# First depth of Q and K projected in its rows, maxima 8 ahead, last down product token-major: an attention and mixture-of-experts block on eight cores

## The edit

Depth 0 of Q and K is projected straight into its rows: the weights' columns are spread, each three times, over a cleared 128-column tile, so that the product has the rows of QX and KX; ScalarE writes a signed, rounded copy with the shift row in its bias (lift), and VectorE adds it to the product. The other depths are projected later (LATE), while the first maxima run: ScalarE reads each bank twice, GpSimd makes the remainder, and SyncE and ScalarE's queue lay the rows. The order of the pairs over slots and depths is such that pairs 0 and 1 need depth 0 alone. The 32 zero products ahead of the loop go, those in the first steps begin at step 0, and two are added to each late step. Maxima run 8 entries ahead instead of 10; the output is turned in step 5 of 8 instead of 3. The casts of the expert weights stand in the loop, their loads are later. Routing of the second group is one expert step earlier. The last down product has tokens on partitions, and the sum of the other experts is added by a product with the identity.

```diff
-ROW_GROUPS = [(0, 1), (1, 2), (2, 4)]
-
-AHEAD = 10
-TURN_AFTER = 2
-IDLE_FIRST, IDLE_STEP, IDLE_MORE = 32, 6, 3
+SIGNS = 4
+ROW_GROUPS = [(1, 2), (2, 4)]
+
+AHEAD = 8
+TURN_AFTER = 0
+IDLE_STEP, IDLE_MORE = 6, 3
+IDLE_FROM = 0
+LATE_AT = [1, 2, 3, 5, 6]
+TURN_OUT = 5
 IDLE_UNTIL = 8
 IDLE_COLS = 256
 UNITS = 2 * GT
 LAG = 2
 PBUF = 4
+IDLE_AGAIN, IDLE_LAST = ENTRIES - AHEAD - LAG, 2
...
-    return 2 * (quad % 2), 2 * (quad // 2) + odd
+    return (0, 2, 2, 0)[pair % 4], pair // 2
...
+LATE = [("q", 0), ("k", 0), ("k", 1), ("v", 0), ("v", 1)]
+LATE_PARTS = 3
...
+        FIRST = [(QX[:, 0, :], psO[:, :], 0, 0), (KX[:, 0, 0:BANK], psM[:, :], 1, 0), (KX[:, 0, BANK:S], wide[1][:, 0:BANK], 1, 1)]
+
+        def late_bank(j):
+            return (psO, psM, psO, psO, psM)[j]
+
+        def parts_of(i, part):
+
+            kind, half = LATE[i]
+            return q_parts[:, part, :] if kind == "q" else k_parts[:, part, half * BANK:(half + 1) * BANK]
+
+        def signs(kind):
+
+            first = 0 if kind == "q" else 2
+            return signs_sb[:, first:first + 1], signs_sb[:, first + 1:first + 2]
...
+            sp.wait_ge(kx_cleared, 1)
+            sp.wait_ge(q_cleared, 1)
+            for t in Q_TERMS:
+                lay_q(sp, 0, t)
             for pg in range(PGS):
                 load_shift(pg)
-                if pg < NX - WBUF:
-                    e = WBUF + pg
+                if pg == 0:
+                    for t in K_TERMS:
+                        if K_PART[t] == 1:
+                            lay_k(sp, 0, t)
+                    for t in Q_TERMS:
+                        lay_q(sp, 1, t)
+                if pg == 1:
+                    for t in K_TERMS:
+                        lay_k(sp, 1, t)
+                if pg == 2:
+                    for e in range(2, WBUF):
+                        load_expert(e)
...
+            def low_part(i):
+
+                pool.wait_ge(part_high, i + 1)
+                pool.wait_ge(late_read, i + 1)
+                nc.gpsimd.tensor_tensor(parts_of(i, 1), late_x[:, i, :], parts_of(i, 0).bitcast(F32), ALU.subtract).then_inc(part_low, 1)
...
-                half, which = ((0, 1), (1, 1), (0, 0))[i]
-                pe.wait_ge(wqkv_in[which], 16)
+                _, target, which, half = FIRST[i]
                 pe.wait_ge(x_in[half], 16)
-                nc.tensor.matmul(SPLITS[i][1], wqkv_sb[:, which * E:(which + 1) * E], xT_sb[:, half * BANK:(half + 1) * BANK],
+                nc.tensor.matmul(target, w_rows_sb[:, which, :], xT_sb[:, half * BANK:(half + 1) * BANK],
                                  start=True, stop=True).then_inc(projected, 1)
 
-            for i in range(len(SPLITS)):
+            for i in range(len(FIRST)):
+                pe.wait_ge(rows_spread, FIRST[i][2] + 1)
                 project(i)
...
-                tile, half = divmod(v, 2)
+                half, tile = divmod(v, GT)
                 slot, at = slot_of(pair)
                 for i, (first, last) in enumerate(ROW_GROUPS):
-                    if (g, v) == (0, 0) and slot == 0 and at == first:
+                    if (g, v) == (0, 0) and pair % 2 == 0 and at == first:
                         pe.wait_ge(k_rows_in[i], TERMS * 16)
                         pe.wait_ge(q_rows_in[i], TERMS * 16)
-                if m == 1:
-                    pe.wait_ge(part_low, 2)
-                if m == 2:
-                    pe.wait_ge(v_kept, 2)
+                if pg == 0 and tile == 0:
+                    pe.wait_ge(first_laid, 2 + half)
...
+                elif n >= IDLE_AGAIN:
+                    idle_products(IDLE_LAST, psO[:, pg % 2 * P:(pg % 2 + 1) * P], adds=True)
...
+            def project_late(j):
+
+                kind, half = LATE[j]
+                if late_bank(j) is psM:
+                    take_misc(late_read, j + 1)
+                else:
+                    pe.wait_ge(*((late_read, 1 if j == 2 else j) if j > 0 else (first_laid, 1)))
+                if kind == "v":
+                    pe.wait_ge(v_in, 16)
+                    pe.wait_ge(x_in[half], 16)
+                    tiles = KEY_TILES // 2
+                    for u in range(tiles):
+                        token = (half * tiles + u) * P
+                        last = nc.tensor.matmul(late_bank(j)[:, u * P:(u + 1) * P], xT_sb[:, token:token + P], w_v_sb[:, :], start=True, stop=True)
+                else:
+                    last = nc.tensor.matmul(late_bank(j)[:, :], w_qk_sb[:, 0 if kind == "q" else 1, :],
+                                            xT_sb[:, half * BANK:(half + 1) * BANK], start=True, stop=True)
+                last.then_inc(late_projected, 1)
...
+            def last_down():
+
+                f = STEPS - 1
+                pe.wait_ge(h_done, f + 1)
+                pe.wait_ge(up_used, f)
+                pe.wait_ge(out_copied, PGS)
+                for t in range(GT):
+                    for blk in range(BLOCKS):
+                        nc.tensor.matmul(y_turned_in[1][t], hT[:, f % HBUF, blk, t * P:(t + 1) * P], w2_sb[:, f % NX, blk, :], start=(blk == 0), stop=False)
+                pe.wait_ge(y_copied, 2)
+                for t in range(GT):
+                    nc.tensor.matmul(y_turned_in[1][t], yT_sb[:, t * P:(t + 1) * P], ident[:, :], start=False, stop=True).then_inc(y_turned, 1)
...
-            idle_products(IDLE_FIRST, psO[:, 0:G])
...
             for n in range(-AHEAD, ENTRIES + LAG):
                 if 0 <= n < ENTRIES:
                     score(n)
                 if n + AHEAD < ENTRIES:
                     score_max(n + AHEAD)
-                if n < LAG:
+                if n + AHEAD in LATE_AT:
+                    project_late(LATE_AT.index(n + AHEAD))
+                if n == IDLE_FROM:
+                    pe.wait_ge(zero_ready, 1)
+                    pe.wait_ge(late_read, len(LATE))
+                if IDLE_FROM <= n < LAG:
                     idle_products(IDLE_STEP, psO[:, 0:G])
...
-                if n > PER_QUAD and n % PER_QUAD == LAG + 1 and n < ENTRIES:
+                if n > PER_QUAD and n % PER_QUAD == TURN_OUT and n < ENTRIES:
...
+                if f == 6:
+                    route(1)
                 if f < STEPS:
                     up(f)
-                if f == 6:
-                    route(1)
                 if f == 1:
                     project_out(1)
                 if f >= DLAG:
                     down(f - DLAG)
-                if f == NX:
+                if f == NX - 1:
                     turn_shares(1)
                 if f == NX + 5:
-                    turn_y(0)
-            turn_y(1)
+                    turn_y()
+            last_down()
...
+            act.dma_start(w_qk_sb[:, :, :].rearrange("p k c -> p (k c)"), w_qkv[:, 0:2 * E]).then_inc(qk_in, 16)
+            act.dma_start(signs_sb[:, :], head_rows).then_inc(signs_in, 16)
+            act.wait_ge(zero_ready, 1)
+            nc.scalar.activation(unread[:, :], zero_sb[:, 0:1], ACT.Identity)
+            act.wait_ge(weights_cleared, 1)
+            act.wait_ge(qk_in, 16)
+            for which in range(2):
+                rows = w_rows_sb[:, which, :].rearrange("p (s r) -> p s r", r=STRIDE)
+                nc.scalar.copy(rows[:, :, 0:TERMS], w_qk_sb[:, which, 0:SLOTS * D].unsqueeze(2)
+                               .to_broadcast([P, SLOTS * D, TERMS])).then_inc(rows_spread, 1)
+
+            def lift_first(i):
+
+                if i == 0:
+                    act.wait_ge(signs_in, 16)
                 act.wait_ge(projected, i + 1)
-                nc.scalar.copy(parts[:, 0, :], source).then_inc(part_high, 1)
-
-            def keep_v(half):
-                tiles = KEY_TILES // 2
-                act.wait_ge(v_projected, (half + 1) * tiles)
-                act.wait_ge(vx_ready, 1)
-                nc.scalar.copy(VX[:, half * tiles:(half + 1) * tiles, :, 0:D],
-                               wide[1][:, half * BANK:(half + 1) * BANK].rearrange("p (u h d) -> p u h d", u=tiles, d=D)).then_inc(v_kept, 1)
+                scale, bias = signs("q" if i == 0 else "k")
+                nc.scalar.activation(lift[:, i, :], FIRST[i][1], ACT.Identity, scale=scale, bias=bias).then_inc(lifted, 1)
...
+            def read_late(j):
+
+                kind, half = LATE[j]
+                act.wait_ge(late_projected, j + 1)
+                if kind == "v":
+                    tiles = KEY_TILES // 2
+                    act.wait_ge(vx_ready, 1)
+                    nc.scalar.copy(VX[:, half * tiles:(half + 1) * tiles, :, 0:D],
+                                   late_bank(j)[:, :].rearrange("p (u h d) -> p u h d", u=tiles, d=D)).then_inc(late_read, 1)
+                else:
+                    nc.scalar.copy(parts_of(j, 0), late_bank(j)[:, :]).then_inc(part_high, 1)
+                    nc.scalar.copy(late_x[:, j, :], late_bank(j)[:, :]).then_inc(late_read, 1)
...
+            for i in range(len(FIRST)):
+                lift_first(i)
             for n in range(-AHEAD, ENTRIES):
```

(138 more changed lines are left out.)

31 lines of the change are left out of this document (13 added, 18 removed).

## The computation

```python
# x is (4, 1024, 128); 16 heads of 8; 8 experts of 256, the best 2 taken
qkv = einsum('bse,ef->bsf', x, w_qkv)              # then q, k, v per head
attn = softmax(einsum('bhsd,bhtd->bhst', q, k) / sqrt(8), axis=-1)
out = einsum('bhst,bhtd->bhsd', attn, v)           # heads joined
x = layernorm(x + einsum('bse,ef->bsf', out, w_out))
probs = softmax(einsum('bsh,eh->bse', x, router_w))
weights, indices = top_k(probs, 2)
weights = weights / (weights.sum(-1) + 1e-6)
gate, up = split(einsum('bsh,ehi->bsei', x, w13))
y = einsum('bsei,eih->bseh', silu(gate) * up, w2)
x = layernorm(x + (take(y, indices) * weights).sum(axis=2))
```

## Baseline

| | before |
|---|---|
| median of three runs | 166.57 us (166.35 to 170.23) |
| profiled execution, its time | 167.66 us |
| its span (slowest core) | 165.6 us |
| PE busy | 151.0 us (91%) |
| DVE busy | 119.8 us (72%), of it 77.4 us in 64 maxima of 1222 ns |
| ACT busy | 95.8 us (58%), of it 65.6 us in 64 exponentials of 1025 ns |
| from 60 to 104 us | PE 43.77, DVE 41.19, ACT 35.38 of 44.00 us |
| granted clock, mean of the cores | 0.987 to 0.996 |

### Profiler output for the unedited kernel

The page is one execution under the profiler, slowest core; times in us unless marked ns, Lnnn a source line. Parts: engine busy times, 40 slices in busy tenths (PEclk is TensorE's granted clock), DMA queues, the critical chain, the costliest instruction groups (busy, mean ns, idle before and its releaser), DMA issues.

```text
span 165.6 us, 4461 instructions; the slowest of 8 cores (162.5 to 165.6 us)
## 1 busy us (share of the span) xinstructions
PE 151.0 (91%) x1874; PEld 106.2 (64%) x1874; DVE 119.8 (72%) x215; ACT 95.8 (58%) x142; POOL 24.4 (15%) x36
## 2 busy tenths in 40 slices
PE   0699799999999999999999999999999999979950
PEld 0258455656666566565665666666799999969930
DVE  4130699988899999999999899805069779158753
ACT  3137000588889787788887967999752464222100
POOL 8919600032033000000000000110001100001000
PEclk9999999999999999999999999999999999999998
DMA  4699695233120000000000000000150000710000
GB/s 96 171 284 226 155 192 117 65 96 95 21 79 6 0 6 0 4 0 4 4 0 4 0 4 0 4 6 0 31 229 0 4 2 2 201 52 4 0 32 32
DMA packets 6675, 9.25 MB, mean 56 GB/s; under 512 B 1104, under 2 KB 4016, under 8 KB 6656
## 3 DMA queue, kind: packets, MB, share of 16 engines
q1 hardware_dynamic: 6560, 8.77, 20.1%
q0 software_dynamic: 96, 0.20, 0.5%
HBM read 6.30 MB, written 0.28 MB: 40 GB/s over the span
## 4 chain that ended last, share of the span: by engine, by line
PE 70%; DMA 11%; issue 8%; ACT 5%; DVE 2%; POOL 1%; SPq 1%; POOLq 0%; DVEq 0%
PE psO L477 21%; PE wide L459 14%; PE wide L440 11%; PE psO L413 7%; DMA share_in<-share_scratch 4%; DMA xT_sb<-xT 3%; ACT probs L662 3%; PE wide L575 3%; PE wide L577 2%; PE wide L576 2%; DMA QX<-q_parts 2%; PE wide L609 2%; PE psM L493 2%; PE psM L499 2%; PE wide L400 1%
## 5 line engine op out<-in xcount | busy, mean ns | idle before, releaser
L768 DVE TENSOR_REDUCE maxima<-wide 128x2 f32<-128x1024 f32 x64 | 77.4, 1222 | 11.0 <-PE wide L440 10.2
L662 ACT ACTIVATE probs<-wide 128x1024 f32<-128x1024 f32 x64 | 65.6, 1025 | 17.1 <-PE wide L459 15.8
L477 PE MATMUL psO<-probs,VX 128*32 128x128 f32 x1024 | 41.0, 278 | 0.3
L440 PE MATMUL wide<-KX,QX 32*128 32x512 f32 x128 | 31.4, 486 | 1.5 <-DMA QX<-q_parts 1.1
L477 PEld LDWEIGHTS psO<-probs,VX 128*32 128x32 f32 x1024 | 24.2, 109 | 13.2 <-issue 10.7
L459 PE MATMUL wide<-QX,KX 32*128 32x256 f32 x256 | 32.1, 328 | 0.0
L459 PEld LDWEIGHTS wide<-QX,KX 32*128 32x128 f32 x256 | 18.9, 183 | 11.1 <-issue 9.1
L730 ACT ACTIVATE silu_sb<-wide 128x512 f32<-128x512 f32 x16 | 9.6, 599 | 20.1 <-PE wide L577 16.3
L575 PE MATMUL wide<-x1T_hi,w_hi 128*128 128x256 f32 x64 | 20.3, 317 | 0.0
L577 PE MATMUL wide<-x1T_hi,w_lo 128*128 128x256 f32 x64 | 18.0, 281 | 0.0
L576 PE MATMUL wide<-x1T_lo,w_hi 128*128 128x256 f32 x64 | 18.0, 281 | 0.0
(11 more groups left out here) (92 smaller groups left out, 107.4 us busy)
## 6 DMA issues: line engine op xcount, KB each, us to landing
w_in<-w SPq DMA_DIRECT2D x8, 256.0 KB, 4.0
share_in<-share_scratch SPq DMA_DIRECT2D x2, 768.0 KB, 6.6
w_sb<-w SPq DMA_DIRECT2D x8, 128.0 KB, 4.8
KX<-k_parts SPq DMA_DIRECT2D x6, 128.0 KB, 3.9
KX<-k_parts SPq DMA_DIRECT2D x3, 256.0 KB, 3.8
xT_sb<-xT SPq DMA_DIRECT2D x2, 256.0 KB, 4.1
share_in<-share_scratch SPq DMA_DIRECT2D x2, 256.0 KB, 4.9
QX<-q_parts SPq DMA_DIRECT2D x3, 128.0 KB, 4.0
```

The costliest lines, as they stand in the source:

```text
L440: last = nc.tensor.matmul(target[:, head * BANK:(head + 1) * BANK], QX[rows, at, token:token + P], KX[rows, at, half * BANK:(half + 1) * B ...
L477: last = nc.tensor.matmul(psO[at:at + VCOLS, pg % 2 * P:(pg % 2 + 1) * P], VX[:, j * KT + k, 2 * pair + head, :], probs[:, n % PBUF, head ...
L662: nc.scalar.activation(probs[:, n % PBUF].rearrange("p h t -> p (h t)"), wide[buffer_of("scores", n)][:, :], ACT.Exp, scale=SCALE).then_in ...
L768: nc.vector.tensor_reduce(maxima[:, pg % 2, half, :, tile], wide[buffer_of("maxima", m)][:, :].rearrange("p (h k) -> p h k", h=2), AX_X, A ...
```

## Expected

It took a DMA chain to bound the head, TensorE and VectorE together the loop: 166.6 - 9 (head and loop) - 2.3 (shares) - 1.2 (tail) = 154.1, plus 0.9 for unseen waits: 155.0 us, range 151.5 to 159.5.

## Timing with the edit

Change in run time: -4.6%.

| | before | after |
|---|---|---|
| median | 166.57 us | 158.78 us (158.60 to 159.34) |
| ratio | | 0.9544, 95% interval 0.9503 to 0.9586 |
| profiled execution, its time | 167.66 us | 158.76 us |
| span of the slowest core | 165.6 us | 156.9 us |
| granted clock of the cores | 0.987 to 0.996 | 0.993 to 0.996 |

Executions in which a whole die ran slower at a lower granted clock are left out of the ratios and of the medians of the experiments, so the ratio 0.9544 is not exactly 158.78 / 166.57.

What follows compares the result with a forecast made beforehand.

Steps and rivals of the forecast that it cites:

- The head and the loop: From the start to the last loop step: earlier first exponential less what is given back, together 9 us faster.
- the clock would fall: In the loop: TensorE, half idle until 18 us, drops to 1.2 GHz for 18 steps, about 180 us; slower given 0.03.
- when the first maximum starts: In the head: after X and weights at about 4 us, three projections, lift and addition, first product near 8 us.
- Eight maxima and the first exponential: In the head: eight maxima instead of ten take 9.8 us, first exponential near 18 us, 12 us earlier.
- Given back in the first steps: First loop steps: K's second-depth rows may hold maximum 8 for 1.5 us; weights' casts and copies on ScalarE cost about 1 us.
- The output turned in step 5: In the loop: turning the output in step 5 may return 1 us.
- Late steps: In the loop: two maxima moved in cost 0.6 us; two zero products per late step add up to 1.2 us.
- The shares: Behind the loop: asking for second-group shares one expert step earlier takes about 2.3 us of a 4.37 us DMA wait.
- The last down product: At the end: written token-major, it needs no copy and transposes after it, so statistics come 1 us earlier.
- the shorter root: At the end, after the last statistics: a shorter root saves 0.2 us.
- waits unseen: Whole kernel: an allowance of 0.9 us added to the sum for waits not foreseen.

## Looking back

### Why the prediction had the direction right and the gain too large

The forecast was 155.0 us from 166.6, a gain of 11.6; measured were 158.78 us and 7.8. The head and the loop were put at -9 and the part behind them at -3.5.

**The main cause of the gain is the first depth of Q and K made in its rows without DMA.** With the head of before put back alone (rows laid by DMA, the old order of pairs, the 32 zero products, the weights' casts ahead of the loop), and all else of the change kept, the kernel took 165.67 us, so the head is 6.9 of the 7.8 us. Its first product of maxima waited again for the DMA of Q's rows, until 18.09 us; in the changed kernel it starts at 10.05, and the first exponential at 19.98 us instead of 30.10. That the clock would fall after the opening zero products were taken out, as feared, did not happen: in the profiled execution the granted clock is 0.993 to 0.996 on every core.

**Step that failed first: when the first maximum starts.** The forecast took the row "2.05 PE L400 MATMUL ... x2" of before as two projections of 1.03 us. It is one. The cast that waits for the first half of K begins just after 4.08 + 2.05 = 6.13:

```profile
6.16 0.59 ACT L645 CAST k_parts<-wide 128x512 fp32r<-128x512 f32 x1 [4.13 <-PE wide L400]
```

So the product of one 128x512 bank stands in the trace as two instructions, of 1.06 us or more each there. The terms of the forecast, 4.08 + 3 x 1.03 + 0.59 + 0.7, are 8.46 us, which it called near 8. The first product came at 10.05. Spreading the weights' columns, a step that the sum did not have, starts TensorE at 4.67 instead of 4.08. Q and the first half of K, the only two projections that the first product needs, take until 8.45, that is 3.78 us instead of 3.09. The lift took 0.78 instead of 0.59, and the hand-overs 0.1. The first exponential is so 2.0 us later than forecast. "FP8 and Floating Point Precision", TensorE Precision Notes, in the Trainium skill says that true FP32 takes 4 passes through the array. The trace shows two records for one such product and does not tell the passes apart. The rows of the three projections last 2.07, 1.91 and 1.20 us, and a product of the same shape at 10.71 us 1.13, although the granted clock of that stretch is recorded as 1.00. "TensorE: Matmul & The Clock Gate", What's actually happening, in the Trainium skill says that an idle array is at 1.2 GHz by default and activity releases the throttle. The falling durations agree, the recorded clock does not show it, and no run here tests it.

**Eight maxima and the first exponential: right.** From 10.05 to 19.98 is 9.93 us; 9.8 was forecast.

**Given back in the first steps: less than feared.** The rows of K's second depth held TensorE for 0.90 us, and from exponential 0 to 8 the lead over the kernel before fell from 10.12 to 9.11 us; 2.5 us had been set aside for this and the work crowded onto ScalarE.

**The output turned in step 5: a gain of 1 us was forecast against the kernel before, and none came.** Eight steps took 76.79 - 65.76 = 11.03 us on ScalarE's exponentials against 10.90 before, and from exponential 8 to 54 both kernels took 64.0 us. Its use is inside the changed kernel. With step 3 put back the kernel took 163.47 us, since the turned output and the router then meet on the one shared PSUM bank, TensorE waits 0.56 us, and behind that wait the clock halves on three of eight cores. The cores that kept their clock were about 1 us slower than with step 5.

**Late steps: cost right in kind, too small in the sum.** Two maxima moved into the loop and the zero products were put at 0.6 + 1.2 = 1.8 us. From exponential 54 to the first gate product the lead fell from 9.13 to 6.81, so 2.3 us. Without the zero products the kernel took 157.41 us: they cost 1.4 us and held no clock. The other 0.9 is the two maxima.

**The shares: the failed step behind the loop.** VectorE's wait of 4.37 us was taken as the path, and 2.3 us of it counted as gain. But TensorE makes gate and up products four steps ahead of the down products, and stood still for only 1.1 us of that wait. With the shares put back one step later the kernel took 159.80 us, 1.0 more, with VectorE waiting 4.3 us and TensorE 1.0. "Perfetto Trace Analysis", Optimization Strategies, in the Trainium skill says to optimize the engines that block the path "When the matmul engine is idle waiting for other engines to finish their work". That test, put to the row of TensorE, gives 1.1 us here, and the run 1.0.

**The last down product: a gain put too high.** It was taken to free the copy and the transposes, 1 us, with 0.2 for the shorter root. Put back feature-major, the kernel took 159.45 us, so it is worth 0.7. The sum of the other experts still has to be copied and added by a product with the identity, which starts at 150.96 us behind the last products. The shorter root gives its 0.2: in the traces 0.58 us instead of 0.79 lie between VectorE's first step of it and the normalized output.

The whole, in us (minus is faster; step 5 and the late steps as read from the traces, the shares and the last down product from runs):

| term | forecast | measured |
|---|---|---|
| first exponential | -12 | -10.1 |
| first steps | +2.5 | +1.0 |
| output in step 5 | -1 | 0 |
| two maxima, late zero products | +1.8 | +2.3 |
| shares one step earlier | -2.3 | -1.0 |
| last down product | -1 | -0.7 |
| shorter root | -0.2 | -0.2 |
| waits unseen | +0.9 | not seen |
| together | -11.3 (-11.6 with the head and the loop rounded up to -9) | -8.7 |

The -8.7 is the difference of the two profiled executions; between the medians it is -7.8.

By the runs in which one part was put back alone: head -6.9, shares -1.0, last down -0.7, late zeros +1.4, together -7.2 of the measured -7.8. The missing -0.6 is what fewer maxima ahead, step 5, the shorter root and the order of the steps leave together. It was not run apart, and it is about as small as what the comparisons across runs can tell. Eight maxima ahead are no gain alone: with that put into the kernel before, it took 168.49 us, 1.1% more.

### What to carry to other kernels

Before a duration goes into a sum, find the instruction that waits for the result and check that it starts where the row ends: "x2" can be one product in two instructions. Price a wait by what the engine that sets the stage loses in it, not by the engine that shows the longest wait. Constants that place work in a pipeline (how far ahead, in which step) share banks with each other; one changed alone can turn a gain into a collision.

### What was not expected of the hardware

A wait of TensorE of 0.56 us, in a stretch in which it was busy for 3.44 of 4.00 us, was followed by a granted clock of 0.50 (1.2 GHz) on some cores and not on others. With the output turned in step 3, core 3 had it and took 161.9 us; core 0 had the same wait and the same 3.44 us, stayed at 1.00 there and took 157.3. With eight maxima ahead in the kernel before, cores 0, 1, 6 and 7 had a mean clock of 0.968 to 0.977 and core 3, with the same wait, 0.992. In all ten executions of these two kernels at least one core lies below 0.98. The kernels without this collision (the changed kernel, and it without the late zeros, with the shares later, with the last down product feature-major and with the old head) show no core under 0.988 in their profiled executions. The kernel before, also without it, showed one core at 0.977 (165.9 us) in one execution of twenty in the comparisons. So the fall goes with the collision and is not bound to it, and that the wait is the cause was not isolated: with eight maxima ahead other waits, of 0.36 and 0.52 us on core 3, stand near it, and with step 3, where it is TensorE's only wait in the stretch, five cores had it and kept their clock.
